# Slot results copied by two engines: odd tiles by ScalarE, even tiles by VectorE

### What is the reference?

```python
logits = x @ router_w.T + expert_bias[None, :]          # 160 experts, 8 for each token
...
h1 = silu(einsum('th,eih->eti', x, w_gate))             # up: 128 -> 64
h1w = h1 * combine.T[:, :, None]
routed = einsum('eti,ehi->th', h1w, w_down)             # down: 64 -> 128
shared = silu(x @ w_gate_shared.T) @ w_down_shared.T
return routed + shared
```

### What was edited?

The copy of the odd tiles' bank goes from VectorE to ScalarE, where it stands behind the activation of the next group and ahead of the next fetches. Each engine's copy counts on a semaphore of its own, and whoever waited for two counts on the one (the store, the down product, the first matmuls of the attention behind) waits for one count on each.

```diff
 def store(g):                                   # SyncE
     G = r * GROUPS + g
-    sp.wait_ge(s["gout"], 2 * G + 2)
+    sp.wait_ge(s["gout"], G + 1)
+    sp.wait_ge(s["goutact"], G + 1)
...
 def down(g):                                    # TensorE
...
-    after(pe, s["gout"], 2 * G - 2)
+    after(pe, s["gout"], G - 1)
+    after(pe, s["goutact"], G - 1)
...
+def odd_tiles(g):                               # ScalarE
+    G = r * GROUPS + g
+    act.wait_ge(s["gdown"], G + 1)
+    after(act, s[f"stored{G % 3}"], 16 * (G // 3))
+    own = yg[:, G % 3].rearrange("p (k e) d -> p e k d", e=2)
+    nc.scalar.activation(own[:, 1], bank[5 + 2 * (G % 2)][:].rearrange("p (k d) -> p k d", d=D), ACT.Copy)\
+        .then_inc(s["goutact"], 1)
...
     if g + 1 < GROUPS:
         hidden(g + 1)
+    odd_tiles(g)
     if g + 3 < GROUPS:
         fetch(g + 3)
...
     dve.wait_ge(s["gdown"], G + 1)              # VectorE
     after(dve, s[f"stored{G % 3}"], 16 * (G // 3))
     own = yg[:, G % 3].rearrange("p (k e) d -> p e k d", e=2)
-    for e in range(2):
-        nc.vector.tensor_copy(own[:, e], bank[4 + 2 * (G % 2) + e][:].rearrange("p (k d) -> p k d", d=D))\
-            .then_inc(s["gout"], 1)
+    nc.vector.tensor_copy(own[:, 0], bank[4 + 2 * (G % 2)][:].rearrange("p (k d) -> p k d", d=D))\
+        .then_inc(s["gout"], 1)
```

More of the change, by code:

```diff
@@ L317, in build @@
                                 "table tabled tablein0 tablein1 scattered0 scattered1 sup shidden sdown sadded "
-                                "x0 x1 x2 x3 w0 w1 w2 w3 gturned gleft gright gup ghidden gdown gout stored0 stored1 stored2 "
+                                "x0 x1 x2 x3 w0 w1 w2 w3 gturned gleft gright gup ghidden gdown gout goutact stored0 stored1 stored2 "
                                 "fetched0 fetched1 fetched2 fetched3 fetched4 fetched5 fetched6 fetched7 fetched8 uploaded wup combined")
@@ L1464, in attn1_tensor @@
                 pe.wait_ge(M1["gleft"], HALVES * GROUPS)
-                pe.wait_ge(M1["gout"], 2 * HALVES * GROUPS)
+                pe.wait_ge(M1["gout"], HALVES * GROUPS)
+                pe.wait_ge(M1["goutact"], HALVES * GROUPS)
                 for k in range(3):
```

### What does the profiler show before the change?

One profiled execution on the slowest core, in us unless ns is written; L12 is line 12 of the kernel. 1 busy time (PEld: TensorE's weight loads), 2 busy tenths in 40 slices (PEclk: granted clock), 3 DMA queues, 4 the chain that ended last, 5 costly groups with the idle time before them and its releaser, 6 DMA issues.

```text
span 2394.1 us, 41934 instructions
## 1 busy us (share of the span) xinstructions
PE 1594.5 (67%) x12646; PEld 1324.8 (55%) x12646; DVE 1533.9 (64%) x4405; ACT 879.9 (37%) x1814; POOL 1155.8 (48%) x1159
## 2 busy tenths in 40 slices
PE   4785999899988774447767766763765777677000
PEld 3564888888886653346656654452544666566000
DVE  6474555555546779537767776977875766777333
ACT  3574555555535544112222115742861222211000
POOL 1342000000003347777656637756774765764676
PEclk9896888988876987679887877976987988777555
DMA  9863877787734432469998855512436999986222
GB/s 335 229 145 54 149 129 133 144 136 131 133 54 108 117 93 81 145 210 328 314 300 280 263 186 129 128 41 82 131 113 181 317 325 296 298 265 224 89 57 56
DMA packets 363816, 414.68 MB, mean 173 GB/s; under 512 B 49669, under 2 KB 298441, under 8 KB 363593
## 3 DMA queue, kind: packets, MB, share of 16 engines
q1 hardware_dynamic: 281576, 323.85, 50.7%
q0 software_dynamic: 32768, 67.17, 9.3%
q10 hardware_dynamic: 49248, 20.99, 3.4%
HBM read 237.49 MB, written 174.33 MB: 172 GB/s over the span
## 4 chain that ended last, share of the span: by engine, by line
PE 37%; DVE 20%; POOL 11%; issue 9%; SPq 9%; DMA 8%; ACT 4%; DVEq 2%; ACTq 0%; POOLq 0%
PE bank L1179 8%; POOL slots_in L1113 5%; POOL yr L1127 5%; SPq L923 4%; PE bank L977 4%; PE bank L989 3%; DVE ysum L1064 3%; DMA slots_out<-yg 3%; PE bank L1220 3%; PE bank L1001 3%; PE bank L1212 2%; SPq L1143 2%; DVE yg L1099 2%; DVE yr L1063 2%; PE bank L1187 1%
## 5 line engine op out<-in xcount | busy, mean ns | idle before, releaser
L1113 POOL DMA_INDIRECT slots_in<-xn_all,into x512 | 503.8, 984 | 280.5 <-issue 173.3
L1127 POOL DMA_INDIRECT yr<-slots_out,row x432 | 421.1, 975 | 261.6 <-issue 123.0
L977 PE MATMUL bank<-ident,xg 128*128 128x128 f32 x1152 | 199.3, 329 | 255.8 <-DVE half_T L1075 161.5
L977 PEld LDWEIGHTS bank<-ident,xg 128*128 128x128 f32 x1152 | 159.3, 169 | 279.2 <-issue 235.7
L1024 ACT ACTIVATE half_T<-bank 128x512 f32<-128x512 f32 x144 | 86.0, 597 | 573.4 <-PE bank L977 381.4
L1381 DVE SCALAR_TENSOR_TENSOR score<-score,causal 128x384 f32<-128x384 f32 x256 | 146.8, 614 | 220.1 <-ACT score L1282 220.0
L1099 DVE COPY yg<-bank 128x512 f32<-128x512 f32 x288 | 184.7, 684 | 158.5 <-PE bank L1001 107.4
L1179 PE MATMUL bank<-v,score 128*128 128x65 f32 x1536 | 224.4, 303 | 39.5 <-DVE y_tok L1399 39.2
L1371 POOL TENSOR_TENSOR qk_parts<-qk_rest,qk_parts 128x512 bf16<-128x512 f32 x32 | 40.7, 1294 | 417.3 <-ACT qk_parts L1312 417.3
L1179 PEld LDWEIGHTS bank<-v,score 128*128 128x128 f32 x1536 | 212.2, 219 | 48.3 <-DVE score L1381 35.0
L989 PE MATMUL bank<-half_T,score 128*64 128x128 f32 x2304 | 196.9, 325 | 0.0
(11 more groups left out here) (213 smaller groups left out, 3458.2 us busy)
## 6 DMA issues: line engine op xcount, KB each, us to landing
xg<-slots_in SPq DMA_DIRECT2D x144, 512.0 KB
slots_out<-yg SPq DMA_DIRECT2D x144, 512.0 KB
spread<-roots SPq DMA_DIRECT2D x32, 1024.0 KB, 8.9
slots_in<-fill SPq DMA_DIRECT2D x16, 1536.0 KB, 5.5
slots_in<-fill SPq DMA_DIRECT2D x6, 3072.0 KB, 26.3
wd<-in_moe_experts ACTq DMA_DIRECT2D x576, 32.0 KB
wd<-in_moe_experts SPq DMA_DIRECT2D x576, 32.0 KB
bounce<-qk_parts SPq DMA_DIRECT2D x32, 384.0 KB, 2.8
```

Source lines behind the costliest of these rows:

```text
L977: last = nc.tensor.transpose(bank[j // QUAD][:, (j % QUAD) * P:(j % QUAD + 1) * P], xg[:, G % 4, j * D:(j + 1) * D], ident[:])
L1113: nc.gpsimd.indirect_dma_start(slots_in, bass.IndirectOffsetOnAxis(into8[:, half, at:at + 1], 0), xn_all[:, own_tiles(r) + t, :], None).th ...
L1127: nc.gpsimd.indirect_dma_start(gathered_rows(u)[:, k, :], None, slots_out[half], bass.IndirectOffsetOnAxis(row8[:, half, at:at + 1], 0))\
```

### What were the times without the change?

| what | value |
|---|---|
| time, median of 3 runs | 2394.49 us (2393.75 to 2400.73) |
| the profiled execution: time, span | 2395.7 us, 2394.1 us |
| mean granted TensorE clock | 0.804 of full speed |
| TensorE busy | 1594.5 us (67%) |
| VectorE busy | 1533.9 us (64%) |
| GpSimd busy | 1155.8 us (48%) |
| ScalarE busy | 879.9 us (37%) |
| 288 copies of slot results by VectorE | 184.7 us, 684 ns each |

### Faster or slower?

The kernel needs nearly the same time, 0.46% less.

The changed kernel takes 2385.13 us (median of 19 runs, 2372.62 to 2394.72) against 2394.49 us (19 runs, 2382.45 to 2406.81): a ratio of 0.9954, with a 95% interval of 0.9936 to 0.9973. It is 9.4 us faster, and the interval is clear of 1.

A forecast was written before the change was run, and what follows sets the result against it. VectorE and TensorE taking turns were taken to bound the combining stages, transfers the routing stages. From 2394 us, minus 20 us gained and plus 9 us lost, it forecast 2383 us, range 2369 to 2404 us.

The forecast's parts named there:

- What bounds the combining stages: Combining stages: VectorE and TensorE take turns, two groups taking 12.5 and 11.4 us; one VectorE stretch holds both slot copies.
- One of them moves to ScalarE ... 0.65 us for each of 16 combines, in two such stages: Two combining stages: moving one slot copy from VectorE to ScalarE gains 0.65 us per combine, about 20 us.
- The loss of 9 us in the routing stages: Two routing stages: late left copies on ScalarE cost 0.1 to 0.2 us for each of 72 groups, some 9 us.
- The wait that was foretold: Routing stages: ScalarE's left copy comes late now and then, behind the odd copy and four fetches taking 2.89 us to issue.
- let them absorb the gain: Routing stages: transfers 1.00 busy and VectorE waiting 2.12 us for the store, so a shorter VectorE gains nothing.
- Its sum for ScalarE: Routing stages: odd copy, fetches, left copy and activation take about 4.7 us against a 4.9 us period, just inside.
- The strongest way to a slower kernel: Routing stages: ScalarE's order bounds at 5.4 us a group, 36 us more, kernel 2410 us; chance of slower 0.21.

### Why was the prediction right in its time and wrong in both of its terms?

The time was foretold at 2383 us and came to 2385.13 us, but as the difference of two terms that were both too large: a gain of 20 us in the combining stages and a loss of 9 us in the routing stages. That the two errors nearly cancelled was luck. A combining stage is one in which VectorE also combines the previous half's gathered results, a routing stage one in which it does routing for the next half; there are two of each. The main cause of the measured gain is a VectorE stretch in the two combining stages, from the slot copies to the first multiplication of a combine, that became 0.20 us shorter in mean for each of 32 pairs of groups, with the products behind it 0.1 us shorter; each of these stages went from 192.5 to 188.8 us between its first and its last down product (means of eight and six stages from several traces), 7.4 us in both. The tail behind the last group, where the last results are gathered and combined, fell from 175.6 to 174.5 us (means of four and three traces). Together that is 8.5 us of the 9.4 us measured; with both kernels run once more the gain was 12.7 us.

- **What bounds the combining stages: right.** The step said that VectorE and TensorE take turns there, and that VectorE's stretch with the slot copies and the combine decides. With ScalarE copying in these two stages alone the kernel took 2384.87 us beside 2399.13 us for the kernel before; with ScalarE in the routing stages alone it took 2394.97 us. Those last 4.2 us have no explanation, as the stages of that kernel are no shorter than before.
- **"One of them moves to ScalarE ... 0.65 us for each of 16 combines, in two such stages": the failed step.** The copy's whole duration was taken for its share of the path. While the two slot copies ran, VectorE's own queue did two register loads of 0.34 us each, which read the places of the next weights, and began on the addresses of eight weight copies; with one copy left, the queue paces the stretch, and of 0.65 us only 0.20 us was won (2.16 to 1.96 us, means over the traces of the two kernels). Shown by doing the loads earlier, during VectorE's wait for the down product: in the changed kernel that made the stretch 1.48 us and the kernel 2363.8 us; in the kernel before, which took 2399.1 us in the same comparison, it left the stretch at 2.09 us and the kernel at 2392.4 us, more of a gain than so small a change in the stretch explains. The trace of the changed kernel agrees: at the last combine of its first combining stage, where no loads and no weight copies follow, the stretch fell from 1.21 to 0.61 us, by the whole copy.
- **What came on top: not in the prediction.** The products that follow the stretch also became shorter, 5.31 to 5.22 us in mean, since fewer of them ran at the lower clock (below). Stretch and products make 0.3 us a pair, some 9 us in all; some 2.6 us went at the starts of the combining stages, where the second and third down product now come 3.8 to 3.9 us and 3.7 to 3.8 us after the one in front, and came 3.1 and 3.1 to 3.2 us after it before.
- **The loss of 9 us in the routing stages, "0.1 to 0.2 us for each of 72 groups": failed too, it was not there.** The wait that was foretold is in the trace (TensorE's transposes wait 25.4 us for ScalarE's left copy between 1056 and 1216 us, 2.4 us before), but the wait replaced one for VectorE's right copy (30.1 us before, 5.1 us after). These stages take 157.1 us with ScalarE's copy and 157.2 us without (means of eight each). The transfers are 0.96 to 0.97 busy there and probably set their length, though no run changed them; the prediction had let them absorb the gain, and should have let them absorb the loss as well. Its sum for ScalarE, a round of 4.7 us in a period of 4.9 us, was off on both sides: the period was that of one stretch, and 157 us for 35 groups is 4.5 us a group; ScalarE's round fitted into that, with activations that overlap (0.60 us each, started 0.49 us apart at 1161.36 and 1161.85 us).
- **The strongest way to a slower kernel, ScalarE's order as the bound of the routing stages at 5.4 us a group: did not come.** A routing stage would have grown by some 18 us; with ScalarE's copy it stayed at 154 to 159 us.

On how an engine's queue can work while the engine copies, the Trainium skill's page "Vector Engine (DVE) Microarchitecture Reference", section "What the handler produces", says that the sequencer's handler commits each instruction to a hardware FIFO that the engine drains. By that the sequencer is free for the register loads while an earlier copy runs, and the traces agree: in the kernel before, two loads of 0.34 us start at 1314.3 and 1314.7 us while the slot copies run from 1314.30 to 1315.59 us; in the changed kernel the second load starts at 1317.23 us, during a slot copy that runs from 1316.84 to 1317.53 us.

### What carries over to other kernels?

A copy that is moved off an engine gives back its duration less what it had covered: look for register loads and address arithmetic in the engine's queue behind it, and move those into a wait first or together with it. Here the copy alone brought 9 to 13 us, the earlier loads alone 7 us (of which the trace accounts for 2 us), and both together 35 us. In the stages with the transfers 0.96 to 0.97 busy, a wait that moved from one engine to another cost nothing that could be measured (157.2 and 157.1 us), so there look first at whether anything but the transfers can lengthen the stage.

### What was not expected of the hardware?

In the combining stages, TensorE's products between two VectorE stretches (transposes, up products and down products) come in two lengths in the kernel before, some 4.8 and 5.8 us, for the same 40 matmuls and transposes. Two of them by windows of the kernel before (window and its length in us, then busy us and instructions of PE, PEld, DVE, ACT and POOL, granted clock, DMA share, GB/s):

```profile
1308.48:1314.28 5.80, 5.80 (x41) 4.99 (x42) 2.62 (x11) 1.19 (x2) 4.28 (x6) 0.52 0.95 297
1320.84:1325.66 4.82, 4.82 (x41) 4.16 (x42) 2.61 (x11) 1.20 (x2) 3.60 (x5) 0.65 0.91 290
```

The granted clock is 0.52 in the long one, that is the 1.2 GHz level nearly throughout, and 0.65 in the short one, in which it rises to 2.4 GHz: the same line's 16 down products took 1.96 us and then 1.12 us. TensorE had stood still for 3.5 us before either. Of the 30 such phases of a trace 15 were long before, 12 or 13 with the copy moved, and 6 with the loads early as well, where TensorE stood still for 2.88 us before the one that was read (a short one), and where two phases at the start of a stage even ran at the upper level throughout (granted clock 1.00) and took 3.2 us. That is how a VectorE stretch that is 0.48 us shorter made a pair 0.79 us shorter. Why one phase rises early and the next doesn't was not tried.

The Trainium skill's page "TensorE: Matmul & The Clock Gate", section "What's actually happening", has it that "the default state is throttled, and activity releases the throttle". The rows agree as far as they go: both phases start at the lower level after TensorE stood still, and the clock rises while TensorE works, in the short one at 1324.29 us (granted clock 0.51 up to there and 1.00 behind) and in the long one only at 1314.05 us (0.50 up to there). Not every phase starts low: in the changed kernel one that began at 1312.05 us, after 3.09 us of standing still, had the upper level until 1312.82 us and the lower one behind.
